# A message-passing kernel with rounds of 25 tiles instead of 15, two of them copied instead of one

## What was changed

A round is five batches, 25 tiles, of which two are helped (the last tile of batches 2 and 4), so POOL gathers 23 of 25. There are 129 rounds for a layer instead of 215. In a helped tile ACT and DVE copy lanes 0 to 119; lanes 120 to 127 are fetched by SP, one DMA of one table row for each lane, whose address comes from a register. `col_rows` is zero in those eight lanes, and `rows_ring` is zero in the others, so that the two parts are added by PE. For each round ACT copies 160 columns and DVE 80 in every layer. The loop bodies of ACT and DVE hold four rounds instead of two; that of PE stays at two. The rings have five slots instead of three, and several buffers now share memory with ones used at other times. Some semaphores are merged over the layers.

```diff
@@ -39,7 +39,7 @@
 SB = 5
-RING = 3
+RING = 5
 T = -(-E // (P * SB * RING)) * SB * RING
 ITERS = T // (SB * RING)
 BATCHES = ITERS * RING
@@ -47,14 +47,15 @@
 ZERO_ROW = P * T
-MAX_REGS = 32
-ACT_COLS = [[(0, 32), (32, 64), (64, 96)], [(0, 32), (32, 60), (60, 88)], [(0, 32), (32, 60), (60, 88)]]
-DVE_COLS = [[(96, 108), (108, 120), (120, 128)], [(88, 104), (104, 116), (116, 128)],
-            [(88, 104), (104, 116), (116, 128)]]
+ACT_COLS = [[(0, 0, 32)], [(0, 32, 64)], [(0, 64, 80), (1, 0, 16)], [(1, 16, 48)], [(1, 48, 80)]]
+DVE_COLS = [[(0, 80, 100)], [(0, 100, 120)], [(1, 80, 96)], [(1, 96, 108)], [(1, 108, 120)]]
 HEAD, TAIL = 3, 2
 PAIRS = (ITERS - HEAD - TAIL) // 2
-COL_R, COL_C = RING - 1, SB - 1
-POOL_TILES = [SB - (r == COL_R) for r in range(RING)]
+UNROLLED = 2
+assert PAIRS % UNROLLED == 0
+ROW_LANE, ROWS = 120, P - 120
+HELPED, COL_C = (2, 4), SB - 1
+POOL_TILES = [SB - (r in HELPED) for r in range(RING)]
 NT = -(-N // P)
@@ -121,17 +122,21 @@
         rows_ring = sb("rows_ring", [P, RING, SB, D])
         state_ring = sb("state_ring", [P, RING, SB, D])
         attr_ring = sb("attr_ring", [DE0, RING, SB * P])
-        lo_hot = sb("lo_hot", [P, RING, SB, P], BF16)
-        hi_hot = sb("hi_hot", [P, RING, SB, HI], BF16)
+        hot_words = RING * SB * P // 2
+        lo_hot = dst_sb[:, 0:hot_words].bitcast(BF16).rearrange("p (r c l) -> p r c l", r=RING, l=P)
+        hi_hot = dst_sb[:, hot_words:hot_words + RING * SB * HI // 2].bitcast(BF16).rearrange(
+            "p (r c h) -> p r c h", r=RING, h=HI)
         hid_ring = sb("hid_ring", [D + 1, RING, SB * P])
-        idx_row = sb("idx_row", [1, P], I32)
-        col_rows = sb("col_rows", [D, 2, P])
+        idx_row = sb("idx_row", [1, len(HELPED), P], I32)
+        col_rows = sb("col_rows", [D, 2, len(HELPED), P])
         row_ring = sb("row_ring", [P, NRING, NB], I32)
-        agg = sb("agg", [P, NRING, NB, D])
+        agg = rows_ring[:, :, :, :].rearrange("p r c d -> p (r c) d")[:, 0:NRING * NB, :].rearrange(
+            "p (q c) d -> p q c d", q=NRING)
         act_t = sb("act_t", [P, NRING, NB, D])
-        feat = sb("feat", [P, NRING, NB, D])
+        feat = state_ring[:, :, :, :].rearrange("p r c d -> p (r c) d")[:, 0:NRING * NB, :].rearrange(
...
@@ -168,11 +173,11 @@
         bank = [ctx.enter_context(nc.psum_tensor(f"bank{k}", [P, 512], F32)) for k in range(8)]
         term = bank[0:RING]
-        hid_ps = bank[3:5]
+        hid_ps = bank[5:7]
         count_ps = bank[7]
         iota_ps = bank[6][:, P:2 * P]
         tail_ps, shift_ps, whole_ps, before_ps = bank[3], bank[4], bank[5], bank[6]
-        turned_ps = bank[5]
+        turned_ps = bank[7][:, 0:D]
         tr_ps = bank[0:2]
         msg_ps = bank[2:4]
         root_ps = [bank[4:6], bank[6:8]]
...
         act_turn, dve_turn, idx_turn = sem("scalar_turn"), sem("vector_turn"), sem("index_turn")
         act_copied = [sem(f"columns_copied_by_scalar_{k}") for k in LAYERS]
         dve_copied = [sem(f"columns_copied_by_vector_{k}") for k in LAYERS]
-        state_init = [sem(f"state_init_{k}") for k in LAYERS]
+        state_init = sem("state_init")
         hid_mm = sem("hidden_product_ready")
...
@@ -274,13 +282,13 @@
             with eng.Fori(1, ITERS) as i:
                 body(i, False)
-        def sided_loop(eng, body):
+        def sided_loop(eng, body, pairs=1):
             for i in range(HEAD):
                 body(i, i % 2, i == 0, i < 2, False)
-            with eng.Fori(0, PAIRS) as j:
-                body(j * 2 + HEAD, 1, False, False, False)
-                body(j * 2 + (HEAD + 1), 0, False, False, False)
+            with eng.Fori(0, PAIRS // pairs) as j:
+                for n in range(2 * pairs):
+                    body(j * (2 * pairs) + (HEAD + n), (HEAD + n) % 2, False, False, False)
             for i in range(ITERS - TAIL, ITERS):
                 body(i, i % 2, False, False, i == ITERS - 1)
...
@@ -398,15 +398,34 @@
             def load_src(k, b, r):
                 sp.dma_start(src_ring[:, r, :], src[:, bass.ds(b * SB, SB)]).then_inc(src_loaded[r], 16)
+            def load_rows(k, i, h, first, more):
+                r = HELPED[h]
+                if first and h == 0:
+                    for q in range(NRING):
+                        sp.wait_ge(stored[k][q], 16 * NITERS)
+                if not first:
+                    sp.wait_ge(scanned[k] if k == 2 else term_ready[k], (i - 1) * RING + r + 1)
+                sp.wait_ge(row_idx_loaded[h], (k * ITERS + i + 1) * 16)
+                sp.sem_inc(idx_turn, 1)
+                rows = load_columns(mybir.EngineType.SP, h, ROW_LANE, P)
+                for lane, row in zip(range(ROW_LANE, P), rows):
+                    sp.dma_start(rows_ring[lane:lane + 1, r, COL_C, :], table[k][bass.ds(row, 1), :]
+                                 ).then_inc(rows_loaded[k][h], 16)
+                if more:
+                    load_idx(i + 1, [(h, ROW_LANE, P)], row_idx_loaded[h])
             def load_attr(k, b, r):
                 attr, width = (ea17, DE1P) if k == 2 else (ea32, DE0)
                 sp.dma_start(attr_ring[0:width, r, :], attr[:, bass.ds(b * (SB * P), SB * P)]
                              ).then_inc(attr_loaded[r], 16)
-            def load_idx(i, begin, end, loaded):
-                lanes = src[begin:end, bass.ds(i * (RING * SB) + (COL_R * SB + COL_C), 1)]
-                with nc.allow_non_contiguous_dma("one index of each lane"):
-                    sp.dma_start(idx_row[0:1, begin:end], lanes.rearrange("p o -> o p")).then_inc(loaded, 16)
+            def load_idx(i, pieces, loaded):
+                for h, begin, end in pieces:
+                    lanes = src[begin:end, bass.ds(i * (RING * SB) + (HELPED[h] * SB + COL_C), 1)]
+                    with nc.allow_non_contiguous_dma("one index of each lane"):
+                        sp.dma_start(idx_row[0:1, h, begin:end], lanes.rearrange("p o -> o p")).then_inc(loaded, 16)
             def first_loads(k):
...
-                    load_idx(0, *DVE_COLS[k][r], dve_idx_loaded[r])
+                    load_idx(0, DVE_COLS[r], dve_idx_loaded[r])
             def edge_phase(k):
                 def body(i, first, more, ahead):
                     for r in range(RING):
                         if more:
-                            sp.wait_ge(gathered[k][r], (i + 1) * 16 * POOL_TILES[r])
+                            sp.wait_ge(gathered[r], (k * ITERS + i + 1) * 16 * POOL_TILES[r])
                             sp.sem_inc(idx_turn, 1)
                             load_src(k, (i + 1) * RING + r, r)
                             sp.wait_ge(act_copied[k], i * RING + r + 1)
...
                         sp.wait_ge(scanned[k], i * RING + r + 1)
                         sp.dma_start(running_v[:, bass.ds((i * RING + r) * BD, BD)], flat(state_ring[:, r])
@@ -451,12 +475,12 @@
                             sp.wait_ge(dve_copied[k], RING)
                             for q in range(RING):
-                                load_idx(1, *DVE_COLS[k][q], dve_idx_loaded[q])
+                                load_idx(1, DVE_COLS[q], dve_idx_loaded[q])
                         if ahead:
...
-                    pe.wait_ge(gathered[k][r], (i + 1) * 16 * POOL_TILES[r])
-                    cols = POOL_TILES[r] * D
-                    last = nc.tensor.matmul(term[r][:, 0:cols], ident[:, :], flat(rows_ring[:, r, 0:POOL_TILES[r], :]),
-                                            start=False, stop=r != COL_R)
-                    if r == COL_R:
-                        pe.wait_ge(act_copied[k], (i + 1) * RING)
+                    pe.wait_ge(gathered[r], (k * ITERS + i + 1) * 16 * POOL_TILES[r])
+                    if r in HELPED:
+                        pe.wait_ge(rows_loaded[k][HELPED.index(r)], (i + 1) * 16 * ROWS)
+                    last = nc.tensor.matmul(term[r][:, 0:BD], ident[:, :], flat(rows_ring[:, r]),
+                                            start=False, stop=r not in HELPED)
+                    if r in HELPED:
+                        pe.wait_ge(act_copied[k], i * RING + r + 1)
                         pe.wait_ge(dve_copied[k], (i + 1) * RING)
-                        last = nc.tensor.matmul(term[r][:, COL_C * D:COL_C * D + D], col_rows[:, side, :],
+                        last = nc.tensor.matmul(term[r][:, COL_C * D:COL_C * D + D],
+                                                col_rows[:, side, HELPED.index(r), :],
                                                 MSG_W[k][:, :], start=False, stop=True)
                     last.then_inc(term_ready[k], 1)
...
                     if not first:
                         pe.wait_ge(combined[k], (i - 1) * RING + r + 1)
-                    if r == COL_R:
-                        pe.wait_ge(act_copied[k], (i + 1) * RING)
+                    if r in HELPED:
+                        pe.wait_ge(act_copied[k], i * RING + r + 1)
                         pe.wait_ge(dve_copied[k], (i + 1) * RING)
```

(97 more changed lines are left out.)

## The computation

```python
def conv(x, src, dst, edge_attr, W_msg, W_edge, W_root, b):      # layers 0 and 1, edge_attr has 32 columns
    msg = x[src] @ W_msg + edge_attr @ W_edge
    agg = jax.ops.segment_max(msg, dst, num_segments=N)
    return where(isneginf(agg), 0, agg) + x @ W_root + b         # then leaky_relu
def last(x, src, dst, edge_attr):                                # layer 2, edge_attr has 17 columns
    w = relu(edge_attr @ W1.T + b1) @ W2.T + b2
    agg = jax.ops.segment_sum(w * x[src], dst, num_segments=N)
    return relu(x @ Ws.T + bs + agg @ Wn.T + bn)
```

## The kernel as it stood

| quantity | before |
|---|---|
| time, median of 3 runs | 11888.73 us (11886.46 to 11889.41) |
| the profiled execution: time, span | 11894.18 us, 11892.5 us |
| busy: PE, PE weight load, DVE, ACT, POOL | 80%, 56%, 57%, 54%, 75% |
| chain of waits that ended last: POOL, issue, DMA, DVE, PE | 44%, 29%, 14%, 6%, 3% |
| granted TensorE clock, mean | 1.0 of full speed |

### One profiled run, no edit

The page is one execution under the profiler, slowest core; times in us unless marked ns, Lnnn a source line. Parts: engine busy times, 40 slices in busy tenths (PEclk is TensorE's granted clock), DMA queues, the critical chain, the costliest instruction groups (busy, mean ns, idle before and its releaser), DMA issues.

```text
span 11892.5 us, 340627 instructions
## 1 busy us (share of the span) xinstructions
PE 9481.5 (80%) x30390; PEld 6636.1 (56%) x30390; DVE 6735.7 (57%) x36733; ACT 6456.9 (54%) x60010; POOL 8860.1 (75%) x9339
## 2 busy tenths in 40 slices
PE   7888888888888777777777777768888888888887
PEld 6666666666666655555555555545555555555556
DVE  7666666666666355555454545555555555555553
ACT  5555555555555344444444444446666666666664
POOL 5777777777777677777777777767777777777776
DMA  3333333333333333333333333323333333333333
GB/s 100 97 97 97 97 97 97 97 97 97 97 97 97 77 97 97 97 97 97 97 97 97 97 97 97 97 76 91 91 91 90 91 91 91 91 90 91 91 91 78
DMA packets 1088331, 1115.82 MB, mean 94 GB/s; under 512 B 629190, under 2 KB 876968, under 8 KB 1086434
## 3 DMA queue, kind: packets, MB, share of 16 engines
q0 software_dynamic: 298560, 459.19, 19.2%
q1 hardware_dynamic: 788018, 642.99, 17.2%
q10 hardware_dynamic: 112, 0.04, 0.0%
HBM read 606.03 MB, written 495.01 MB: 93 GB/s over the span
## 4 chain that ended last, share of the span: by engine, by line
POOL 44%; issue 29%; DMA 14%; DVE 6%; PE 3%; SPq 3%; DVEq 2%; POOLq 1%; ACT 0%; ACTq 0%
POOL rows_ring L505 42%; DMA rows_ring<-table,src_ring 9%; DMA src_ring<-in_src 4%; DVE col_rows L1050 3%; PE bank L657 2%; POOL agg L540 2%; DVE state_ring L1098 2%; SPq L409 1%; SPq L448 1%; DVEq L1098 1%; DVEq L1092 0%; DVEq L1050 0%; POOLq L274 0%; PE bank L663 0%; DVE rows_ring L1076 0%
## 5 line engine op out<-in xcount | busy, mean ns | idle before, releaser
L505 POOL DMA_INDIRECT rows_ring<-table,src_ring x9030 | 8556.6, 948 | 2888.2 <-issue 2546.1
L344 ACT COPY col_rows<-feat_all 96x1 f32 x58480 | 5703.2, 187 | 4487.1 <-issue 3642.4
L1050 DVE COPY col_rows<-feat_all 96x1 f32 x24080 | 2794.2, 145 | 2472.1 <-PE bank L657 1824.2
L657 PE MATMUL bank<-rows_ring,ident 128*128 128x480 f32 (+1 forms) x2580 | 2401.0, 1034 | 1572.7 <-DMA rows_ring<-table,src_ring 1567.1
L650 PEld LDWEIGHTS bank<-w_edge_sb,attr_ring 32*128 32x128 f32 x12900 | 2843.4, 324 | 739.9 <-issue 635.5
L650 PE MATMUL bank<-w_edge_sb,attr_ring 32*128 32x96 f32 x12900 | 3154.2, 427 | 11.9 <-DMA attr_ring<-in_ea 10.5
L1098 DVE SCALAR_TENSOR_TENSOR state_ring<-state_ring,keep,bank 128x96 f32<-128x96 f32 x6450 | 2027.4, 314 | 619.2 <-issue 51.4
L695 PE MATMUL bank<-attr_ring,w_h_sb 18*96 18x512 f32 x1290 | 1297.4, 1107 | 645.6 <-DMA attr_ring<-in_ea 638.5
L657 PEld LDWEIGHTS bank<-rows_ring,ident 128*128 128x128 f32 x2580 | 646.5, 311 | 1883.5 <-DMA rows_ring<-table,src_ring 1880.2
L713 PE MATMUL bank<-w_e_sb,hid_ring 97*128 97x96 f32 x6450 | 1556.2, 428 | 0.0
L713 PEld LDWEIGHTS bank<-w_e_sb,hid_ring 97*128 97x128 f32 x6450 | 1445.5, 332 | 119.4 <-issue 117.4
(11 more groups left out here) (108 smaller groups left out, 2163.6 us busy)
## 6 DMA issues: line engine op xcount, KB each, us to landing
running<-state_ring SPq DMA_DIRECT2D x1935, 240.0 KB
rows_ring<-table,src_ring POOLq DMA_INDIRECT x9030
attr_ring<-in_ea SPq DMA_DIRECT2D x1290, 80.0 KB
src_ring<-in_src SPq DMA_DIRECT2D x1935, 2.5 KB
attr_ring<-in_ea SPq DMA_DIRECT2D x645, 45.0 KB
idx_row<-in_src SPq DMA_DIRECT2D x1290, 0.0 KB
idx_row<-in_src SPq DMA_DIRECT2D x1075, 0.1 KB
idx_row<-in_src SPq DMA_DIRECT2D x860, 0.1 KB
```

The lines of the kernel that those rows point to most:

```text
L344: last = copy(col_rows[:, side, lane:lane + 1], feat_all[0:D, bass.ds(col, 1)])
L505: pool.indirect_dma_start(rows_ring[:, r, c, :], None, table[k][:, :], bass.IndirectOffsetOnAxis(ap=src_ring[:, r, c:c + 1], axis=0),).the ...
L657: last = nc.tensor.matmul(term[r][:, 0:cols], ident[:, :], flat(rows_ring[:, r, 0:POOL_TILES[r], :]), start=False, stop=r != COL_R)
L1050: last = v.tensor_copy(col_rows[:, side, lane:lane + 1], feat_all[0:D, bass.ds(col, 1)])
```

## Timing with the edit

The kernel now needs 4.5% more time.

| quantity | before | after |
|---|---|---|
| time, median of 4 runs | 11888.36 us | 12427.76 us (12424.23 to 12432.19) |
| ratio of after to before | | 1.0453, 95% interval 1.044 to 1.0465 |
| span of the profiled execution | 11892.5 us | 12430.5 us |
| its granted TensorE clock, mean | 1.0 | 0.665 |

The changed kernel is 4.5% slower, where 1.2% faster was forecast.

The account below looks back on a forecast made before the run. POOL was taken to bound all edge phases at 1.25 us a gather; 129 fewer gathers take 161 us off, to about 11728 us, and 22 us added gives 11750 us, range 11715 to 11880 us.

Parts of the forecast that it names:

- POOL bounds the kernel before at 1.25 us a gather, and 129 fewer are worth 161 us: All three edge phases: time goes by POOL's gathers, 9030 falling to 8901, which takes 161 us off.
- The 22 us: Layer 0 and longer first and last rounds: an allowance of 22 us added to about 11728 us.
- The sixteen single rows: SP's row fetches in each round: a batch or two until needed, the deeper ring taking up jitter; no time added.
- Copies and register loads of ScalarE, 5.5 us a batch, just fit: ACT, 32 lanes a batch: about 2.4 us of register loads plus 3.06 us of copies, beside POOL's 5.75 us.
- VectorE in layer 0 at 5.7 to 5.9 us a batch, right at the pace: DVE in layer 0, from 10.7 to 16 lanes a batch: 4.7 us with copies, register loads another 1.2, partly hidden.
- The way to a slower kernel: DVE in layer 0, or ACT, bounds at about 6.1 us a batch: about 11955 us; chance of slower 0.10.

Follow-up runs that it names:

- the last one: The changed kernel with four rows of each helped tile from SP, the other four lanes on VectorE, in pieces of multiples of four: 11832.27 us, ratio 0.9967.

## Review

### Why the prediction was wrong

The main cause: the changed kernel is bound by what SyncE (SP) issues, not by GpSimd (POOL). SP's instructions of a round of 25 tiles take 30.65 us end to end, where POOL needs 28.75 for its 23 gathers; the indices for POOL are issued by the same SP, so POOL falls to SP's pace. Without SP's row fetches the kernel took 11712.69 us, and with all row fetches but with five other index loads a round taken off SP 11712.31 us, against 12427.76. The difference of 715 us (698 by the ratios to the kernel before, which took 11888 us beside the changed kernel and 11872 us beside the other two) is 1.80 to 1.85 us for each of 387 rounds; a round lost 2.1, 1.9 and 1.4 us in the three layers, 1.8 on average.

- **POOL bounds the kernel before at 1.25 us a gather, and 129 fewer are worth 161 us.** This was right about the kernel before, and about the saving once SP is relieved: both relieved kernels took 159 us less than the kernel before of their session. The 22 us that the forecast added for layer 0 and the ends of the layers did not show in them.
- **The sixteen single rows that SP fetches in a round "have a batch or two until they are needed".** This is the step that failed: it gave them no cost. It asked when the rows are needed, not what they cost the engine that issues them. When SP fetched seven rows of each helped tile instead of eight, the kernel took 12136.63 us, so one row DMA took 0.35 to 0.38 us of the time (275 us by the ratios or 291 by the times, for 774 of them). With register load, index load and waits, two blocks of eight add about 10.3 us to a round. The trace of the kernel before had the other term: in layer 0 SP waited 922 us in 3000, nearly always for VectorE's scan, so it was occupied for 2078 of 3000 us. That is 0.81 us for a tile (15 tiles took 17.5 us), and 20.2 us for 25 tiles. 20.2 + 10.3 = 30.5, above 28.75, and near the 30.65 seen. No sum was made for SP; issuing isn't counted as busy, and SP had no row in the page's busy times.
- **Copies and register loads of ScalarE, 5.5 us a batch, just fit.** They fit, with a little more room than forecast: 2.0 us for registers instead of 2.4, and 3.06 us for 32 columns, in the trace after, and the two kernels with SP relieved kept POOL's pace with them.
- **VectorE in layer 0 at 5.7 to 5.9 us a batch, right at the pace.** Nearly right: at 16 columns a batch it fits (2404 gathers in 3000 us with the row fetches gone, VectorE busy 4.5 us of the 5.7 of a batch). At 17.6 columns a batch it no longer does: with four rows of each helped tile on SP and the other four lanes on VectorE, layer 0 took 29.55 us a round and the kernel 11832 us, and VectorE's work led the chain of waits there. No run tests that last reading.
- **The way to a slower kernel.** The forecast named VectorE or ScalarE as the next bound and gave slower a chance of 0.10. A new bound was what came, on an engine that had not been summed.
- **TensorE's clock.** It reads 1.0 up to about 4100 us and half from there on, and one might blame it. It is no cause: layer 0, at the full clock, was already at 30.8 us a round, and one and the same kernel takes the same time either way. Without the row fetches, two executions at a mean clock of 0.663 took 11713.62 and 11711.14 us and two at 1.0 took 11711.75 and 11714.09 us.

The Trainium skill, DMA: Bandwidth & Descriptors, section "Issuing engines are not separate DMA queues", says that starting DMAs on several engines saves only the time of the issuing sequencer, usually small beside the DMA itself. Small as it is for one row, here it set the time: each row kept off SP took 0.35 to 0.38 us from the kernel, since SP's queue was full, with 17 us of waiting in 3000.

### What to carry to other kernels

Sum the issue time of a queue as one sums an engine: occupied time per round is the stretch less its waits, and every small DMA added costs its issue, whatever slack its data have. Work moved off a bound engine pays only until the next queue or engine reaches the round's pace, so write that sum for each of them, SP included. When VectorE loads registers from SBUF in bulk, begin and end the pieces at multiples of four words.

### What the runs showed of the hardware

- **Register loads depend on where they begin.** VectorE loads node numbers into registers before its column copies. In the changed kernel it loads 12, 16 and 20 indices that begin at a multiple of four in 0.85, 1.10 and 1.35 us, 0.063 us for each further index. Thirteen from lane 98 or 111 took 3.24 and 3.29 us, and 22 from lane 102 5.29 us, about 0.25 us an index; 22 from lane 80, where only the length isn't a multiple of four, took 2.19 us, more than the 1.96 us of 24 from lane 80. Putting the pieces at multiples of four brought the kernel from 15230.76 to 11832.27 us. Even then a load isn't always at 0.063 us an index: 20 from lane 104 took 1.65 us. Why is open. The Trainium skill, DMA: Bandwidth & Descriptors, section "Latency and other measured facts", gives a register load (`tensor_load`) a floor of about 600 ns, which the compiler amortizes by unrolling four times. Eight indices took SP 0.70 us, above that floor, but four took it 0.48 us in the two kernels with four rows a tile, below it, and the measurement decides (min, median and max in ns of the one with pieces in multiples of four):

```profile
L343 SPq TENSOR_LOAD <-idx_row x774: 462/477/691, 115.1 to 11667.5; - x194
```

- **A row DMA of 384 bytes occupies SP for 0.23 us by its record and about 0.4 us from one to the next.** Eight stand in 3.16 us and seven in 2.76 us. Between the records stand two register instructions of 0.07 us together; the rest is not in the records.
- **A recorded clock of half cost nothing here.** The granted clock read 1.00 (2.4 GHz) in layer 0 and 0.50 (1.2 GHz) after it. Ten float32 matmuls of the edge terms, each behind a weight load, stand in the timeline with 2.44 us at either, and PE was busy 2190 us of 2800 in layer 1 at 0.50 without the row fetches and 2185 us at 1.00 with VectorE's indices loaded once. The Trainium skill, TensorE: Matmul & The Clock Gate, section "Wait — 56ns, not 53.3ns?", gives matmuls back to back about twice the spacing at 1.2 GHz that they have at 2.4 GHz; these records don't show it, and the measurement decides.
- **Whether the clock falls changes from one execution of a kernel to the next.** The kernel before had a mean of 0.663 in 10 of 23 executions beside the experiments. Beside the last one, four such took 11870.77 to 11872.13 us and five at 1.0 took 11869.15 to 11872.92 us. It fell in 2 of 4 executions of the kernel without row fetches, in 1 of 4 with VectorE's indices loaded once, and in all 18 of the other kernels with rounds of 25 tiles. In the changed kernel it fell in the pause between layers 0 and 1 and read 0.50 to 0.51 from there on; the same pause in the profiled execution of the kernel before left it at 1.00 (after, then before):

```profile
4100.00:4120.00 20.00, 5.10 (x22) 4.21 (x20) 4.29 (x17) 0.00 (x0) 8.77 (x10) 0.55 0.14 36
3880.00:3900.00 20.00, 3.72 (x14) 3.48 (x14) 2.93 (x8) 0.00 (x0) 11.15 (x12) 1.00 0.15 31
```

Why it falls in some executions stays open; nothing was tried on it.
